# Index columns copied in the middle of the preceding chunk, and three additions for the sum of five tiles

## The diff under test

It has two parts that have nothing to do with each other.

The copy of the index columns leaves the head of the chunk. The columns of chunk 0 are copied ahead of the loop; in the middle of each chunk c, before gather 32, POOL waits until chunk c - 1 has used its rows and copies the columns of chunk c + 1 into the other `idx` tile. The last chunk copies nothing, and for that the last two chunks are written out behind the loop, which runs one time less.

The reduction of line 1507 becomes three additions on VectorE: tiles 0 and 1 plus tiles 2 and 3 (1024 elements, in place), tile 0 plus tile 1 (512), and tile 0 plus the residual into `fin` (512). Each of the first two counts on a new semaphore, `paired`, for which the next one waits.

```diff
-        def chunk_pool(e, c, par, i, col):
+        def copy_indices(e, par, col):
+            e.tensor_copy(idx[par][:, :], keys[1][:, bass.ds(col, U)].bitcast(I32)).then_inc(idx_ready, 1)
+
+        def chunk_pool(e, c, par, i, col, more=True):
 
             e.wait_ge(edge_used, c - 1 + OPEN)
-            e.tensor_copy(idx[par][:, :], keys[1][:, bass.ds(col, U)].bitcast(I32)).then_inc(idx_ready, 1)
             e.wait_ge(idx_ready, c + 1 + OPEN)
-
             e.sem_inc(idx_taken, 1)
             for j in range(U):
+                if more and j == U // 2:
+
+                    e.wait_ge(edge_used, c + OPEN)
+                    copy_indices(e, 1 - par, col + U)
                 e.indirect_dma_start(gath[par][:, j, :], None, node_rows,
                                      bass.IndirectOffsetOnAxis(ap=idx[par][:, j:j + 1].bitcast(U32), axis=0)
                                      ).then_inc(gathered[par], 16)
@@
                 e.wait_ge(weighed, n + 1 + OPEN)
+                e.tensor_tensor(yo[b][:, 0:2, :], yo[b][:, 0:2, :], yo[b][:, 2:4, :], ALU.add).then_inc(paired, 1)
+                e.wait_ge(paired, n * 2 + 1 + OPEN)
+                e.tensor_tensor(yo[b][:, 0, :], yo[b][:, 0, :], yo[b][:, 1, :], ALU.add).then_inc(paired, 1)
+                e.wait_ge(paired, n * 2 + 2 + OPEN)
                 e.wait_ge(fin_saved, n - DEEP + 1 + OPEN)
-                e.tensor_reduce(fin[b][:, :], yo[b][:, :, :].rearrange("c e t -> c t e"), AX,
-                                ALU.add).then_inc(fin_ready, 1)
+                e.tensor_tensor(fin[b][:, :], yo[b][:, 0, :], yo[b][:, NE, :], ALU.add).then_inc(fin_ready, 1)
@@
-            with e.Fori(0, (EPIECE + TPIECE) // 2) as i:
+            copy_indices(e, 0, 0)
+            with e.Fori(0, (EPIECE + TPIECE) // 2 - 1) as i:
                 for par in range(2):
                     chunk_pool(e, i * 2 + par, par, i, (i * 2 + par) * U)
+            for par in range(2):
+                c = EPIECE + TPIECE - 2 + par
+                chunk_pool(e, c, par, c // 2, c * U, par == 0)
```

More of the change, by code:

```diff
@@ L282, in program @@
         weighed = sem("weighed")
+        paired = sem("paired")
         fin_ready = sem("fin_ready")
@@ L1575, in _ @@
             for t in (biased, centered, probs_ready, chunk_step, diff_ready, edge_used, *y_evac, gate_step, gates_ready, fin_ready,
-                      gate_asks, gate_asks2, turn_asked, node_done, weighed):
+                      gate_asks, gate_asks2, turn_asked, node_done, weighed, paired):
                 e.sem_inc(t, OPEN)
```

## What the kernel has to compute

```python
h = (x_flat @ W_gat).reshape(M, HEADS, NUM_EXPERTS)
src = jnp.concatenate([edge_index[0], loops]); dst = jnp.concatenate([edge_index[1], loops])
a_src = (h * att_src).sum(-1);  a_dst = (h * att_dst).sum(-1)
e = jax.nn.leaky_relu(a_src[src] + a_dst[dst], negative_slope=0.2)
...
msg = h[src] * alpha[:, :, None]
agg = jax.ops.segment_sum(msg, dst, num_segments=M)...
topk_s, topk_i = jax.lax.top_k(scores, TOP_K);  w = jax.nn.softmax(topk_s, axis=-1)
for ei in range(NUM_EXPERTS):
    g = jnp.where(topk_i == ei, w, 0.0).sum(-1)
    hh = jax.nn.gelu(x @ W1[ei] + b1[ei], approximate=False)
    out = out + g[..., None] * (hh @ W2[ei] + b2[ei])
```

## The kernel as it stood

| what | value |
|---|---|
| three runs, median (lowest to highest) | 8385.45 us (8373.65 to 8385.57) |
| the profiled execution | 8383.43 us, its span 8381.6 us |
| POOL busy | 4782.3 us, 57% of the span |
| VectorE busy | 3885.8 us, 46% |
| TensorE busy | 2890.6 us, 34% |
| ScalarE busy | 1783.3 us, 21% |
| gathers of line 1287 | 4352, 4162.4 us busy |
| reductions of line 1507 | 64, 288.0 us busy |

### One profiled run, no edit

How to read it: one execution, slowest core, us unless ns; L and a number is a source line. 1 busy time by engine, 2 the same in 40 slices (tenths; PEclk the granted TensorE clock), 3 DMA queues, 4 the chain that set the end, 5 groups by cost and what they waited for, 6 DMA issues and landing times.

```text
span 8381.6 us, 47959 instructions
## 1 busy us (share of the span) xinstructions
PE 2890.6 (34%) x14234; PEld 1443.6 (17%) x14234; DVE 3885.8 (46%) x4181; ACT 1783.3 (21%) x2553; POOL 4782.3 (57%) x4952
## 2 busy tenths in 40 slices
PE   2557766666312121221212122121212212100578
PEld 2334444443101000000100010000000000000123
DVE  5998888888424223332422333231111212112699
ACT  1334554444111111111111111111111111100000
POOL 0111111211577777777777777777777777776641
PEclk8778888888656565666666566665656656555555
DMA  1001100000222222222222222221111111111455
GB/s 49 19 25 31 32 27 30 27 30 22 61 51 70 52 72 55 68 67 56 67 56 72 55 68 67 56 62 30 40 34 36 35 35 40 28 26 20 140 187 174
DMA packets 284769, 455.20 MB, mean 54 GB/s; under 512 B 121214, under 2 KB 204382, under 8 KB 262366
## 3 DMA queue, kind: packets, MB, share of 16 engines
q1 hardware_dynamic: 134760, 395.02, 13.0%
q0 software_dynamic: 147648, 56.99, 6.8%
q10 hardware_dynamic: 2208, 1.05, 0.0%
HBM read 231.29 MB, written 221.42 MB: 54 GB/s over the span
## 4 chain that ended last, share of the span: by engine, by line
POOL 50%; issue 19%; DVE 3%; PE 2%; DMA 0%; POOLq 0%; ACT 0%; DVEq 0%; ACTq 0%
POOL gath L1287 49%; PE bank L1529 2%; DVE yo L1502 1%; POOL got L1568 1%; DVE fin L1507 0%; POOL idx L1282 0%; DMA gate_rows<-gate_dram 0%; DMA gate_dram<-turned_gates 0%; DVE s L1463 0%; DVE sc L1438 0%; POOL first L1717 0%; DVE s L1436 0%; DVE sc L1450 0%; DVE sc L1442 0%; DVE sc L1457 0%
## 5 line engine op out<-in xcount | busy, mean ns | idle before, releaser
L1287 POOL DMA_INDIRECT gath<-node_rows,idx x4352 | 4162.4, 956 | 1361.7 <-issue 1306.1
L1249 PE MATMUL bank<-xm,w_s 128*128 128x512 f32 x1024 | 628.0, 763 | 3924.7 <-ACT scratch_i L1266 3912.2
L1205 DVE TENSOR_TENSOR adst_in<-bank,gath 128x256 f32<-128x256 f32 x68 | 53.4, 786 | 3058.5 <-DMA gath<-node_rows,idx 3058.5
L1249 PEld LDWEIGHTS bank<-xm,w_s 128*128 128x128 f32 x1024 | 227.6, 241 | 4314.1 <-ACT scratch_i L1266 4167.8
L1269 ACT ACTIVATE bank<-diff 128x256 f32<-128x256 f32 x68 | 26.4, 388 | 4051.1 <-DVE diff L1222 4051.1
L1035 POOL TENSOR_TENSOR scratch_i<-xc,dst_f 128x480 f32<-128x480 f32 x64 | 86.2, 1347 | 1303.9 <-ACT dst_f L952 1303.9
L1192 DVE TENSOR_SCALAR scratch_i<-bank,b_s 128x512 f32<-128x512 f32 x256 | 190.3, 750 | 934.0 <-PE bank L1256 538.4
L1256 PE MATMUL bank<-scratch_i,w_s 128*128 128x512 f32 x1024 | 503.2, 645 | 150.0 <-DVE scratch_i L1192 95.3
L1529 PE MATMUL bank<-gate_rows,choose 4*128 4x512 f32 x512 | 447.0, 1065 | 59.4 <-DVE yo L1502 50.2
L1266 ACT ACTIVATE scratch_i<-bank,b_s 128x512 f32<-128x512 f32 x512 | 344.9, 686 | 255.4 <-PE bank L1249 254.6
L1046 POOL TENSOR_TENSOR x<-xc,dst_f 128x512 f32<-128x512 f32 x64 | 127.6, 2014 | 401.5 <-ACT dst_f L952 401.5
(11 more groups left out here) (215 smaller groups left out, 5754.4 us busy)
## 6 DMA issues: line engine op xcount, KB each, us to landing
gath<-node_rows,idx POOLq DMA_INDIRECT x4352
y_dram<-scratch_i SPq DMA_DIRECT2D x64, 1024.0 KB, 3.9
yo<-y_dram SPq DMA_DIRECT2D x64, 1024.0 KB, 5.2
edge_rows<-rows SPq DMA_DIRECT2D x68, 768.0 KB, 3.4
line<-moved SPq DMA_DIRECT2D x21, 2048.0 KB, 7.0
moved<-line SPq DMA_DIRECT2D x20, 2048.0 KB
scratch_i<-in_x SPq DMA_DIRECT2D x64, 256.0 KB, 2.7
x_dram<-x SPq DMA_DIRECT2D x64, 256.0 KB, 2.2
```

The lines of the kernel that those rows point to most:

```text
L1249: e.matmul(bank[:, k % 2, :], w1_s[:, k // 2, P * (k % 2):P * (k % 2) + P], xm[par][:, :], start=True, stop=True).then_inc(up_full, 1)
L1287: e.indirect_dma_start(gath[par][:, j, :], None, node_rows, bass.IndirectOffsetOnAxis(ap=idx[par][:, j:j + 1].bitcast(U32), axis=0)).then_ ...
```

## A guess before measuring

POOL's gathers were taken to bound the edge stage, and a loop through VectorE the last stage. Index copy 35 plus additions 66 gave 101 us, so 8385.4 - 101 = 8284 us, range 8262 to 8314.

## On the chip

Run time went down by 1.1%.

| | kernel before | changed kernel |
|---|---|---|
| four runs beside each other, median | 8384.33 us (8373.65 to 8385.57) | 8290.98 us (8282.36 to 8296.24) |
| profiled execution, its span | 8381.6 us | 8280.6 us |
| edge stage, start of first to end of last gather | 5540.0 us | 5487.4 us |
| last stage, start of the first line 1502 (1508) to the start of the last | 544.3 us | 499.5 us |

The ratio of the runs is 0.989, with a 95% interval of 0.9873 to 0.9908: 93 us faster by the medians. The forecast was 8284, range 8262 to 8314.

What follows compares the result with a forecast made beforehand.

Steps and rivals of the forecast that it cites:

- Boundary of a chunk: 0.77 us back: Edge stage, POOL between chunks: without the copy the gap between gathers falls from 1.07 to 0.30 us, at 67 boundaries.
- Copy in the middle: 0.25 us: POOL between gathers 31 and 32: the moved copy costs its own 0.25 us, leaving 67 x (0.77 - 0.25) = 35 us.
- second rival: Middle of a chunk: the copy is hidden in the gap between two gathers; 52 + 66 = 118 us, 8267; chance 0.11.
- first rival: Middle of a chunk: the copy costs the next gather part of its preparation, 0.57 us gap; 83 us, 8302; chance 0.18.
- Wait for edge_used, peeled code: 0: Edge stage: the mid-chunk wait is satisfied long before and costs 0; the last two chunks' new code costs 0.
- Additions: 1.22 + 0.68 + 0.68: Last stage, VectorE: times in us of the three additions replacing the 4.50 us reduction; 1.84 us less per quad.
- A group: from 70.8 to 61.6 us: Last stage: five quad tails between quad 1 and the gates each give 1.84 us, 9.2 us a group.
- Seven groups at 9.2 us each: 64.4: Last stage: the seven groups with gates behind them each gain 9.2 us, 64.4 of the stage's 66.
- as now: Last stage, from the gates on: 1.0 us to quad 7's matmuls and 7.27 to the next group's stay unchanged.
- wanted more than a group later: Last stage: a group's gathers take 40 us of 61.6 and are needed late, so slowing by the additions costs 0.
- The last group: TensorE's: The eighth group is bound by TensorE, 72 matmuls in 62.03 us; only the very last tail counts, 1.84 us.
- fourth rival: Last stage: POOL's gathers hold up the additions, 0.9 us a quad, 28 us in all, 8312; chance 0.06.

Runs made afterwards that it cites:

- the kernel with four more: Changed kernel plus four more copies of 64 columns per chunk, ahead of gathers 16, 40, 48 and 56, into an unread tile: 8308.74 us, 39.3 more than the changed kernel.

## Review

### Why the prediction was right, and where it was not

**Boundary of a chunk: 0.77 us back.** Right. The gap is 0.30 to 0.31 at all 67 boundaries; it was 1.06 to 1.07, so 0.76 came back. That satisfied waits and the increment cost nothing was right too.

**Copy in the middle: 0.25 us.** Mis-sized. It is 0.10 us between the gathers, and 0.03 that the gather behind it is longer, together 0.134 by the kernel with four more. The choice between the bounds failed in the assumption that the gap of 0.30 is paid once more behind the copy. Neither the forecast's value nor the second rival's 0 is what happened: the copy lies partly in the gap. The 0.03 stood at the boundary before and has only moved, so the move gives 67 x (0.76 - 0.11) = 44 us, which is what the profiles show between the gathers. The edge stages are 41 apart in two pairs of profiles, since the gathers themselves took 3 us more there, and the runs say 43.0, where the forecast had 35. The first rival (0.57 behind the copy) is refuted. The rule of the Trainium skill (GPSIMD Engine Reference, section 2.1, Instruction dispatch) that a completion holds back only what waits for it gave 35 or more, and the trace agrees: 0.16 without, 0.81 with the wait.

**Wait for edge_used, peeled code: 0.** Right. The waits of POOL show no line for it, and the last chunks, whose code is new there, last 80.1 and 79.8 us, no more than the others.

**Additions: 1.22 + 0.68 + 0.68.** Right: 1.225, 0.692, 0.692. The idle before quad 1 was forecast as 1.8 us and is 1.64 in group 0:

```profile
7780.35 2.29 DVE L1508 TENSOR_TENSOR yo<-yo,bank 128x2048 f32<-128x2048 f32 x1 [1.64 <-PE bank L1538]
...
7784.74 0.69 DVE L1517 TENSOR_TENSOR fin<-yo 128x512 f32<-128x512 f32 x1
7788.45 0.23 DVE L1440 TENSOR_SCALAR s<-got 128x128 f32<-128x128 f32 x1 [3.01 <-DMA got<-edge_rows,idx_d]
```

**A group: from 70.8 to 61.6 us.** Right for a group with nothing else in the way: 61.5, 61.6 and 61.9 in the changed kernel.

**Seven groups at 9.2 us each: 64.4.** Wrong, and this is the step that failed. It was 44.9 us in the first comparison; 57.9 is the additions' whole gain in the experiments, 66 less 8. In the first comparison group 0 gained 1.6 us of its 9.2, group 2 3.8 and group 6 4.0. The working took two things "as now" that the change itself moves. One is group 0: "wanted more than a group later" doesn't hold for the first gates that group 0 computes, whose gathers begin only 30 us ahead of its quad 0. The last of the rows above shows VectorE waiting 3.0 us for them, where the kernel before waited 1.4: it arrives sooner than they do. The other is the 7.27 us for sending and reading the gates. The loads of `yo` follow each other in 5.0 us within a pair of quads where it was 6.8, and in the 4 us before the gates are sent the DMA engines are nearly full. The columns are the stretch, its length, busy us (count) of PE, PEld, DVE, ACT and POOL, TensorE's granted clock, the DMA share and GB/s. Before, in the groups 0 and 4:

```profile
7881.38:7885.38 4.00, 0.48 (x1) 0.18 (x1) 3.74 (x8) 0.28 (x1) 0.21 (x1) 0.50 0.64 196
8164.87:8168.87 4.00, 0.48 (x1) 0.18 (x1) 3.74 (x8) 0.28 (x1) 0.21 (x1) 0.50 0.56 176
```

The changed kernel, groups 0, 1 and 2:

```profile
7819.81:7823.81 4.00, 0.47 (x1) 0.18 (x1) 3.74 (x8) 0.28 (x1) 3.06 (x4) 0.50 0.92 308
7887.26:7891.26 4.00, 0.48 (x1) 0.18 (x1) 3.74 (x8) 0.28 (x1) 0.21 (x1) 0.50 0.86 293
7948.75:7952.75 4.00, 0.47 (x1) 0.18 (x1) 3.74 (x8) 0.28 (x1) 0.21 (x1) 0.50 0.88 307
```

Groups 0 and 2 were slow and group 1 was not. So full DMA engines go with slow gates, and the kernel that holds the loads back shows that the loads cause it, but the share doesn't tell which group is hit. For group 0 the column of POOL tells more. The gathers for group 2 ended at 7880.9 before, 4.5 us ahead of the sending at 7885.4; in the changed kernel they run until 7831.2, over the sending at 7823.8. In all six profiles with the additions in which this sending was traced and has the loads beside it, it took 5.7 to 6.6 us; with the same gathers and no loads it took 1.5 (two kernels), and with loads and no gathers ahead of it mostly 2.9 to 3.7. So there it seems to take both; no kernel has moved the gathers to try it. What picks groups 2 and 6 of the first comparison, which have no gathers ahead of the sending, stays open.

**The last group: TensorE's.** Right. From quad 0 to quad 7 on VectorE it lasts 47.8 us before and after.

**Additions held by POOL's gathers (fourth rival).** Refuted. In the changed kernel's profile 75 of the 192 additions start while a gather is under way; they take 1.22 to 1.23 us and 0.69 us, as those that meet no gather do, and VectorE is idle for at most 0.13 us ahead of an addition. In the other direction the additions are felt: the gathers of the stage went from 0.959 to 1.070 us on average, the 92 that run beside an addition taking 1.225 and the 62 that run beside no VectorE instruction 0.945. That agrees with the Trainium skill's rule (SBUF, State Buffer, section Who interferes with whom) for VectorE first. For the other order, the gather first, the trace doesn't agree with it, as the 75 additions show, and the measurement decides.

A slip that changes nothing: 40 + 101/67 is 41.5 and not 41.6 us.

So the total came within 8 us because two errors of size met, which is luck: 6 to 9 us too little for the copy, and 8 (in the experiments) to 19 us (in the first comparison) too much for the additions.

### What to carry to other kernels

A small operation that a following one waits for costs mostly the wait, not itself: put it where the next instruction on the queue doesn't depend on it, at least as far ahead as its own inputs allow. When a loop through several engines gets shorter, list every transfer that is issued by it and ask what now runs closer together, and cost the first trip round the loop separately. After each gain read again what the next one waits for: between the gates and the next group it went here from the DMAs of the gates to TensorE's quad 7, and back to the DMAs.

### What the runs showed of the hardware

- A gather by indirect DMA starts 0.30 us after the gather before it, 0.16 us after a copy of 0.24 us that waits for nothing, 0.45 us after a copy that had itself waited, and 0.81 us after a copy whose semaphore it waits for.
- A DMA of 64 KB took 1.5 us from issue to landing when the last load had been issued 7 us before it; behind a load of 1.25 MB that SP had issued 2 to 3 us earlier it took 2.9 to 3.7 in most groups, and up to 6.6 in some.
- Additions of 0.69 and 1.22 us with two inputs in SBUF lengthened the gathers beside them from 0.945 to 1.225 us on average; 75 of them that started during a gather were not lengthened themselves.
- Reducing five tiles of 512 with a stride took VectorE 4.50 us, and adding them up in three steps 2.61: a strided reduction may be slower than the additions that it stands for.
